# Feed-forward stage of a decoder layer: the quantising tile held once in PSUM, the shift as a tensor-scalar operation, and the global maximum through TensorE and VectorE

### What is the reference?

```python
x = _layernorm(x + _L0_attn_ref(x, Wq, Wk, Wv, Wo), axis=-1)
x = _layernorm(x + _L0_xattn_ref(x, ctx_1024, ...), axis=-1)
x = _layernorm(x + _L0_ffn_ref(x, weight), axis=-1)       # x: (4, 1024, 1024) f32

def _quant_e4m3(t):
    amax = jnp.max(jnp.abs(t)).astype(jnp.float32)
    scale = jnp.maximum(amax / 448.0, 1e-12)
    return (t.astype(jnp.float32) / scale).astype(jnp.float8_e4m3fn), scale
def _L0_ffn_ref(x, weight):                               # weight: (1024, 1024)
    w_fp8, w_scale = _quant_e4m3(weight)
    x_fp8, x_scale = _quant_e4m3(x.reshape(-1, 1024))
    acc = jnp.matmul(x_fp8.astype(f32), w_fp8.T.astype(f32))
    return (acc * (x_scale * w_scale)).astype(jnp.bfloat16)
```

### Which lines change?

`v` becomes one 128x1024 tile in PSUM in place of two in SBUF, and the divide of a tile waits for the `q` of the tile before. The shift is computed by `tensor_scalar` with `frstd` as its scalar, not by `scalar_tensor_tensor`. The maximum over partitions is taken by VectorE (each partition's maximum copied along 128 columns), TensorE (a transpose into PSUM) and VectorE (a maximum along the row), where GpSimd's `partition_all_reduce` did it.

```diff
--- before.py
+++ after.py
@@ -1818,7 +1818,7 @@
 
         x_in = sb("x2_in", [P, G, D])
         total = sb("x2_total", [P, G, D])
-        v = sb("v", [P, 2, D])
+        amax_rows = sb("x2_amax_rows", [P, P])
         e = sb("e", [P, 2, D])
         q = sb("q", [P, 2, D], BF16)
         xT = sb("xqT", [P, 2, KD, P], BF16)
@@ -1835,8 +1835,11 @@
         shift = sb("fshift", [P, G, 1])
         ps_t = [ctx.enter_context(nc.psum_tensor(f"ps_qT{i}", [P, D], BF16)) for i in range(2)]
         ps_y = [ctx.enter_context(nc.psum_tensor(f"ps_y{i}", [P, D], F32)) for i in range(2)]
+        v = ctx.enter_context(nc.psum_tensor("ps_v", [P, D], F32))
 
         x_loaded = [sem(f"x2_loaded{i}") for i in range(G)]
+        amax_spread = sem("amax_spread")
+        amax_turned = sem("amax_turned")
         amax_ready = sem("amax_ready")
         scale_ready = sem("scale_ready")
         inv_ready = sem("inv_scale_ready")
@@ -1908,6 +1911,8 @@
 
         @block.tensor
         def _(pe):
+            pe.wait_ge(amax_spread, 1)
+            nc.tensor.transpose(ps_y[0][:, 0:P], amax_rows[:], K.ident[:]).then_inc(amax_turned, 1)
             def transpose(g, k):
                 pe.wait_ge(q_ready, count(g, k))
                 after(pe, qT_ready, count(g, k - 2))
@@ -1935,8 +1940,8 @@
             def divide(g, k):
 
                 act.wait_ge(x_loaded[k], g * 16)
-                after(act, q_ready, count(g, k - 2))
-                nc.scalar.activation(v[:, k % 2, :], x_in[:, k, :], ACT.Copy, scale=inv_scale[:]).then_inc(v_ready, 1)
+                after(act, q_ready, count(g, k - 1))
+                nc.scalar.activation(v[:], x_in[:, k, :], ACT.Copy, scale=inv_scale[:]).then_inc(v_ready, 1)
 
             def unload(g, k):
                 act.wait_ge(q_transposed, count(g, k))
@@ -1959,6 +1964,9 @@
 
         @block.vector
         def _(dve):
+            nc.vector.tensor_copy(amax_rows[:], row_amax[:].broadcast_to([P, P])).then_inc(amax_spread, 1)
+            dve.wait_ge(amax_turned, 1)
+            nc.vector.tensor_reduce(amax[:], ps_y[0][:, 0:P], axis=AX.X, op=ALU.max).then_inc(amax_ready, 1)
             dve.wait_ge(amax_ready, 1)
             nc.vector.tensor_scalar(scale[:], amax[:], 1.0 / E4M3_MAX, SCALE_MIN, ALU.mult, ALU.max).then_inc(scale_ready, 1)
             dve.wait_ge(scale_ready, 1)
@@ -1975,14 +1983,14 @@
                 r = k % 2
                 dve.wait_ge(v_ready, count(g, k))
                 dve.wait_ge(power_ready, count(g, k))
-                nc.vector.scalar_tensor_tensor(v[:, r, :], e[:, r, :], E4M3_POWER_MIN, v[:, r, :], ALU.max, ALU.add)\
+                nc.vector.scalar_tensor_tensor(v[:], e[:, r, :], E4M3_POWER_MIN, v[:], ALU.max, ALU.add)\
                     .then_inc(sum_ready, 1)
 
             def subtract_sum(g, k):
                 r = k % 2
                 dve.wait_ge(sum_ready, count(g, k))
                 after(dve, q_transposed, count(g, k - 2))
-                nc.vector.scalar_tensor_tensor(q[:, r, :], e[:, r, :], E4M3_POWER_MIN, v[:, r, :], ALU.max, ALU.subtract)\
+                nc.vector.scalar_tensor_tensor(q[:, r, :], e[:, r, :], E4M3_POWER_MIN, v[:], ALU.max, ALU.subtract)\
                     .then_inc(q_ready, 1)
 
             def statistics(g, k):
@@ -2004,7 +2012,7 @@
 
                 r = k % G
                 dve.wait_ge(rstd_ready, count(g, k))
-                nc.vector.scalar_tensor_tensor(shift[:, r, :], mean_var[:, r, 0:1], -1.0, rstd[:, r, :], ALU.mult, ALU.mult)\
+                nc.vector.tensor_scalar(shift[:, r, :], mean_var[:, r, 0:1], rstd[:, r, :], -1.0, ALU.mult, ALU.mult)\
                     .then_inc(shift_ready, 1)
 
 
@@ -2013,7 +2021,6 @@
 
         @block.gpsimd
         def _(pool):
-            nc.gpsimd.partition_all_reduce(amax[:], row_amax[:], P, RMAX).then_inc(amax_ready, 1)
             pool.wait_ge(inv_ready, 1)
 
             def exponent(g, k):
```

### What did one profiled run look like?

The page is one execution under the profiler, slowest core; times in us unless marked ns, Lnnn a source line. Parts: engine busy times, 40 slices in busy tenths (PEclk is TensorE's granted clock), DMA queues, the critical chain, the costliest instruction groups (busy, mean ns, idle before and its releaser), DMA issues. The chain is left out here.

```text
span 2770.4 us, 46735 instructions
## 1 busy us (share of the span) xinstructions
PE 2559.3 (92%) x14136; PEld 2073.9 (75%) x14152; DVE 1858.6 (67%) x3407; ACT 1317.9 (48%) x3163; POOL 1023.1 (37%) x1363
## 2 busy tenths in 40 slices
PE   8999999979999999999999989999899999995766
PEld 6888888868878787878778867888678787874332
DVE  4333333369999898989889958444455556554998
ACT  2111111158888888988888932010132323211666
POOL 1222222236656656666656622111011010101777
PEclk9999999989999999999999999999999999997998
DMA  5333334222332222223222254443212222122344
GB/s 181 126 122 122 121 121 159 107 103 77 98 103 78 82 81 80 83 78 89 80 80 79 83 186 161 142 153 128 106 46 79 74 88 79 61 76 91 115 155 156
DMA packets 126746, 293.04 MB, mean 106 GB/s; under 512 B 10288, under 2 KB 34096, under 8 KB 126512
## 3 DMA queue, kind: packets, MB, share of 16 engines
q1 hardware_dynamic: 126512, 290.23, 31.7%
HBM read 155.98 MB, written 117.44 MB: 99 GB/s over the span
## 5 line engine op out<-in xcount | busy, mean ns | idle before, releaser
L956 POOL TENSOR_SCALAR prob<-prob,factor 128x512 f32<-128x512 f32 (+3 forms) x768 | 435.8, 586 | 394.0 <-DVE factor L902 394.0
L736 PE MATMUL ps_s<-kT,qT 128*128 128x512 f32 (+2 forms) x1536 | 476.2, 392 | 31.9 <-ACT prob L830 22.9
L830 ACT ACTIVATE prob<-ps_s,neg_max 128x512 f32<-128x512 f32 (+3 forms) x768 | 462.4, 602 | 59.9 <-DVE neg_max L878 59.4
L878 DVE TENSOR_REDUCE neg_max<-ps_s 128x1 f32<-128x512 f32 (+3 forms) x768 | 423.8, 552 | 98.6 <-PE ps_s L741 64.0
L777 PE MATMUL ps_t<-ident,prob 128*128 128x128 f32 x2304 | 385.4, 277 | 12.8 <-DVE pT_lo L913 11.5
L913 DVE TENSOR_TENSOR pT_lo<-ps_t,pT_hi 128x512 fp32r<-128x512 f32 (+2 forms) x640 | 384.1, 601 | 5.7 <-ACT pT_hi L843 5.2
L843 ACT ACTIVATE pT_hi<-ps_t 128x512 fp32r<-128x512 f32 (+2 forms) x640 | 352.5, 551 | 49.4 <-PE ps_t L777 47.1
L777 PEld LDWEIGHTS ps_t<-ident,prob 128*128 128x128 f32 x2304 | 277.9, 141 | 45.4 <-DVE pT_lo L913 13.2
L792 PE MATMUL ps_o<-pT_hi,v_sb 128*128 128x512 f32 (+2 forms) x640 | 261.2, 408 | 8.7 <-ACT y_both L849 8.6
L736 PEld LDWEIGHTS ps_s<-kT,qT 128*128 128x128 f32 x1536 | 239.0, 196 | 38.1 <-ACT prob L830 26.0
L364 ACT ACTIVATE split<-rot 128x1536 fp32r<-128x1536 f32 x32 | 47.7, 1489 | 447.1 <-POOL rot L457 447.1
(11 more groups left out here) (183 smaller groups left out, 4998.2 us busy)
## 6 DMA issues: line engine op xcount, KB each, us to landing
qkv<-split SPq DMA_DIRECT2D x32, 1536.0 KB, 6.3
qk_sb<-qkv SPq DMA_DIRECT2D x15, 2560.0 KB, 11.0
x_in<-x SPq DMA_DIRECT2D x64, 512.0 KB, 3.7
x_in<-in_x SPq DMA_DIRECT2D x32, 512.0 KB, 6.9
y_low<-y_both SPq DMA_DIRECT2D x128, 128.0 KB, 2.6
yT<-y_sb SPq DMA_DIRECT2D x128, 128.0 KB, 2.3
x_res<-in_x SPq DMA_DIRECT2D x32, 512.0 KB, 3.6
x<-x_res SPq DMA_DIRECT2D x32, 512.0 KB, 2.6
```

Of the source, the lines that this page charges most:

```text
L736: last = nc.tensor.matmul(out[:, 0:wide], qT[:, parity, tt * P:(tt + 1) * P], kT[:, group, part, first:first + wide], start=(part == 0), s ...
L830: nc.scalar.activation(prob[c][:, parity, i, first:first + width], ps_s[n % S_RING][:, 0:width], ACT.Exp, bias=neg_max[:, parity, p:p + 1] ...
L878: nc.vector.tensor_reduce(neg_max[:, parity, p:p + 1], ps_s[n % S_RING][:, 0:width], axis=AX.X, op=ALU.max, negate=True).then_inc(max_read ...
L956: nc.gpsimd.tensor_scalar(row, row, factor[:, parity, p:p + 1], 1.0, ALU.mult, ALU.mult).then_inc(p_normed, 1)
```

### How long did it take before?

| what | value |
|---|---|
| median of 3 runs | 2771.05 us |
| span of the profiled execution (the core's own time) | 2770.4 us |
| busy in the span: PE, DVE, ACT, POOL | 92%, 67%, 48%, 37% |
| last `row_amax` update (DVE L1743) | starts 2534.12, 0.16 us |
| first loads of the stage (SP queue L1899) | from 2534.55 |
| first two divides (ACT L1939) | from 2544.68, 2.19 us |
| first q, sixth q, last q (DVE L1985) | start 2555.82, 2577.49, 2750.70 |
| `fshift` (DVE L2007), 128x1, x32 | mean 1786 ns |
| `v` plus power (DVE L1978), 128x1024, x32 | mean 1359 ns |
| `frstd` (POOL L2035), 128x1, x32 | mean 1428 ns |

### What was expected?

The prediction took a one-step dependency loop through the single v, 7.9 us per step, to bound the last stage: +33 us, less 12 for the earlier start and 2 for first add and tail, +19 us: 2789 us, range 2777 to 2800.

### What happened to the run time?

New time over old: 0.9744, so faster.

The changed kernel takes 2701.35 us (median of 4 runs, 2697.30 to 2704.52) against 2771.89 us for the kernel before (median of 4 runs, 2770.71 to 2775.11): a ratio of 0.9744, 95% interval 0.9730 to 0.9758. It is 70.5 us faster, where 18 us slower had been forecast. The profiled execution has a span of 2695.5 us, 74.9 less than that of before.

The account below looks back on a forecast made before the run.

Parts of the forecast that it names:

- The waits would go: Steady step: with v in PSUM and the new shift, waits between GpSimd and VectorE's shift and two big passes should go.
- A ring of 7.9 us per step: Steady step: with single v, divide through q to the next divide closes in one step; 1.26 us more each, +33 us.
- Engines' own work under 5 us, 5.4 us allowed: Steady step: without the waits, each engine's work stays under 5 us and would allow steps of about 5.4 us.
- The strongest case on the other side: Last stage: engines run ahead, dependencies bind less, steps fall to 5.4 us, kernel about 2727 us; chance of faster 0.08.
- Single buffer: Steady step: with one v, divide k waits for q of tile k-1, not k-2, closing the dependency loop in one step.
- The maximum: Start of last stage: TensorE and VectorE maximum takes an estimated 2 us, first exponent starts near 2540, 12 us gained.
- The first pass that adds the power: Start of last stage: the first add, without its wait, gives 1 us.
- The tail: End of the kernel: 1 us gained.

### Why was the prediction wrong?

**Main cause of the measured gain.** In the kernel before, VectorE's two big passes and its tiny shift each read two SBUF tensors, and such an operation and a GpSimd operation did not run together. The residual add held the shift (mean 1786 ns, against 158 ns after), the pass that adds the power held the inverse deviation (1428 ns against 564), and so the two engines took turns. With v in PSUM and the shift as a tensor-scalar operation no operation of VectorE reads two SBUF tensors in the steady step (the inverse deviation enters the shift as a scalar), and the step, from one q to the next, fell from 6.63 to 4.37 us. The profiled executions differ by 74.9 us (2770.4 and 2695.5); the 31 steps between first and last q gave 61.3 of them, the earlier start 13.8. That it is the place of an input shows best in q: with v put back in SBUF its form, its output and its other input stay, and it took 3.00 us in place of 1.20. For the shift the form of the operation changed together with its inputs; a scalar-tensor-tensor shift with one input in PSUM was not tried.

The Trainium skill, page "SBUF — State Buffer", section "Who interferes with whom", states: "A DVE instruction with two SBUF inputs contends with a GpSimd instruction that reads SBUF". The traces agree: an operation of one column took 1.56 us beside the residual add as scalar-tensor-tensor, 0.15 as tensor-scalar.

**The waits would go: right.** It was forecast that these waits vanish, and they did. But the two halves do not add up. With the new maximum in place, changing only the shift left the time unchanged (ratio 0.9943 after 0.9934, the intervals overlap), since q then waited for the same residual add: 3.00 us for work of 1.20. Moving only v took the step to 5.68 us and the kernel to 2734.51. Both together took them to 4.37 and 2701.35.

**A ring of 7.9 us per step: the failed step.** The forecast said that with a single v the ring divide, y, residual add, next exponent, inverse deviation, shift, q closes in one step and lasts 7.9 us, for +33 us. The durations were nearly right, the count of steps was not. The code's stages carry lags, and the residual add has lag 5 where the scaling that feeds it has lag 4; one step is what two equal lags would give. GpSimd therefore adds in step k what ScalarE scaled in step k-1, and the ring closes in two steps with one v (three with two). Two steps may then be no shorter than about 7.8 us, 3.9 each (an estimate from the run that follows), below the 4.37 us measured, in which VectorE is busy all the time. With that lag set to 4 and nothing else changed, the kernel took 2787.35 us with steps of 7.76 us, beside the forecast of 2789 and 7.9: what was forecast was the time of that other schedule. The exponent took 1.12 us there, not the forecast 1.42, which is half of the 2.83 us in the row of the first two exponents before, one of 1.11 us and one of 1.62 with VectorE passes beside it; the hand-overs took a little more than forecast. And with a single v in SBUF, the lag left at 5, a step took 6.56 us, which a ring of 7.9 us closing in one step would not allow.

**What would have caught it.** The rows of a timeline carry no tile numbers: the y that ends just ahead of an x_total (2589.40 and 2590.58 in the kernel before) looks like its input and belongs to the next tile. The list of lags in the code says which it is.

**Engines' own work under 5 us, 5.4 us allowed: a second miss.** Under 5 us held; the 5.4 has no sum behind it in the forecast, and the step came to 4.37. The trace's table of windows (length, busy us of PE, weight load, DVE, ACT, POOL with their instructions, then granted clock, DMA share, GB/s) shows what bounds the step now; the line of 70 us is of the changed kernel, the second fence of the kernel before:

```profile
2600.00:2670.00 70.00, 65.19 (x386) 32.22 (x384) 70.00 (x129) 67.12 (x65) 66.08 (x49) 1.00 0.63 228
```

```profile
2610.00:2740.00 130.00, 89.47 (x461) 41.23 (x470) 123.56 (x158) 81.23 (x79) 101.34 (x60) 0.92 0.49 155
```

VectorE is busy all of the time, ScalarE 96%, GpSimd 94% and TensorE 93% of it. VectorE's time is nearly all work: only the power-of-two pass is over its shortest duration, 745 ns against 680, some 1 us of the 70. Before, 95% of VectorE's time was also called busy, but part of that was an instruction of one column waiting within itself. The strongest case on the other side, steps of 5.4 us, was put at 2727 us, and faster had a chance of 0.08; the measured time lies 26 us beyond even that, about what 26 steps of 4.37 in place of 5.4 us make.

**Single buffer: no cost in the steady steps.** With v single and in SBUF the steps were 6.56 us, the same as with two. In the changed kernel VectorE has no idle time there, since ScalarE's divide (1.12 us) fits behind VectorE's next passes, some 2 us. Only in the first steps, where the statistics pass has not begun, does VectorE wait for the divide, four times 0.64 us. Two buffers in PSUM were not tried.

**The maximum: right.** A maximum by TensorE and VectorE was forecast to let the first exponent start 12 us earlier; in the traces it is 13.8, and putting the all-reduce back alone cost 11.2 us in the medians (2712.57 against 2701.35). The all-reduce itself shows 0.38 us; with it put back it starts 10.5 us behind the end of the last row maximum, and 7.75 us of idle time follow it. The first pass that adds the power no longer waits for GpSimd: 0.7 us less up to the first q, where 1 had been forecast.

**The tail: forecast 1 us less, measured 3.2 more.** TensorE, now busy 65 of 70 us, has three whole products to start after the last q begins, one behind the other; before, two were left to start. That this is the cause of the longer tail is read from the chain alone; no run tried it. The chain of waits of the changed kernel at its end (start, us, what):

```profile
2673.68 3.63 PE ps_y L1929 x16
2677.31 0.45 PE ps_qT L1920 x8
2677.75 6.92 PE ps_y L1929 x32
```

### What carries over to other kernels?

Before pricing a dependency ring in a hand-staggered pipeline, write the step number of each link from the code's lags and count in how many steps it closes; one wrong lag turned a bound of 3.9 us into one of 7.9. When VectorE shares a step with GpSimd, look at every VectorE operation with two SBUF tensors, tiny ones too, for a duration over that of its shape; clear all of them, since the wait passes to the next one. A single buffer cost nothing per step here, because its refill fits behind other work of its consumer.

### What did the runs show of the hardware?

An operation of one column, a scalar-tensor-tensor with both inputs in SBUF, was held until the residual add of 2.1 us ended (2606.05 against 2606.04, with v in PSUM), and the trace counts that as busy. Tensor-scalar with a column of SBUF as its scalar was not held (0.15 us at 2589.39, inside x_total's 2588.79 to 2590.93).

The large single-source pass is not free of this either. In the changed kernel one power-of-two pass, alone 0.68 us, took 1.47 beside an x_total that ran until 2555.95:

```profile
2553.81 2.14 POOL L2038 TENSOR_TENSOR x_total<-x_in,y 128x1024 f32<-128x1024 f32 x1 [0.84 <-ACT y L1955]
...
2555.03 1.47 DVE L1980 TENSOR_SCALAR e<-e 128x1024 int32<-128x1024 int32 x1
```

Its mean is 758 ns, against 680 before, and GpSimd's exponent takes 1.44 us where the pass overlaps it and 1.12 alone. The Trainium skill, page "SBUF — State Buffer", section "Who interferes with whom", states that a tensor-scalar operation can run in a mode that uses both ports, and contends with GpSimd in it; the 1.47 us agrees.

GpSimd's all-reduce over partitions, 0.38 us of work, stood between 12.79 us of idle time, of which 10.5 behind the end of the last row maximum, and 7.75 us; for neither does the profile show a releaser. What fills them was not tried; that they go with the all-reduce was shown both ways.

The granted TensorE clock in the steady steps was 0.92 before, where TensorE was busy 89 of 130 us, a mean over stretches at its upper level (2.4 GHz) and shorter ones at its lower (1.2 GHz). After, where it was busy 65 of 70, it was 1.00, the upper level throughout. The steps were set by VectorE and GpSimd taking turns before and by VectorE's own work after, not by TensorE.
